# A recurrent state in two buffers, with one product per step moved from VectorE to GpSimd

### What does this kernel compute?

```python
def step(S, inp):
    logits_t, k_t, v_t, beta_t, q_t = inp
    _, idx = jax.lax.top_k(logits_t, TOP_K)
    mask = jnp.zeros_like(logits_t).at[rows, idx].set(1.0)
    sm = jax.nn.softmax(logits_t, axis=-1)
    uw = mask * sm
    uw = uw / (uw.sum(-1, keepdims=True) + 1e-08)
    kn = k_t / (jnp.linalg.norm(k_t, axis=-1, keepdims=True) + 1e-06)
    retrieved = jnp.einsum('bnij,bnj->bni', S, kn)
    delta = v_t - retrieved
    outer = delta[..., :, None] * kn[..., None, :]
    S_upd = jnp.tanh(beta_t[..., None] * S + outer)
    w = uw[..., None, None]
    S_new = (1.0 - w) * S + w * S_upd
    Sq = jnp.einsum('bnij,bj->bni', S_new, q_t)
    block_out = Sq * (Sq * jax.nn.sigmoid(Sq))
    out_t = jnp.einsum('bn,bnd->bd', sm, block_out)
    return (S_new, out_t)
```

### What was edited?

The state alternates between two buffers, the second of which takes the place of PRD; TH goes. As soon as the state of a step stands, ScalarE writes (1 - w) times it into the other buffer (`keep_state`). Tanh is taken in place in ZB, and ScalarE no longer scales it; VectorE's update is now ZB * w + the kept part. The product of the new state with the query is made by GpSimd, at the start of the next step; VectorE no longer makes it.

```diff
@@ -43,10 +43,10 @@
 C_END = C_EPS + 1
 
 
-PER_CELL = 167
+PER_CELL = 134
 CELL_SEMS = (
-    "scaled", "p_proj", "p_copied", "p_b", "p_bt", "p_ss", "p_norm", "p_lc", "p_le", "vq_copied", "p_beta",
-    "z_ready", "th_done", "w_ready", "sq_product", "sq_summed", "sq_reduced", "sq_ready", "sq_t", "bo_ready", "co_ready", "co_copied",
+    "scaled", "s_ready", "w_known", "kept", "p_proj", "p_copied", "p_b", "p_bt", "p_ss", "p_norm", "p_lc", "p_le", "vq_copied", "p_beta",
+    "z_ready", "th_done", "sq_product", "sq_summed", "sq_reduced", "sq_ready", "sq_t", "bo_ready", "co_ready", "co_copied",
     "f_var", "f_rstd", "f_xn", "f_tr", "f_xa", "f_q", "f_k", "f_v", "f_vt",
     "f_s", "f_m", "f_e", "f_t", "f_pc", "f_pv", "f_y", "f_yt", "f_yc", "f_pj", "f_x2",
     "h_var", "h_rstd", "h_xn", "h_tr", "h_xm", "h_lg", "h_c", "h_ex", "h_gate",
@@ -271,8 +271,8 @@
 
 
 
-        St = SC[:, 0:1024]
-        PRD, ZB, BS, TH, PQ = (SC[:, k * 1024:(k + 1) * 1024] for k in range(1, 6))
+        STATE = (SC[:, 0:1024], SC[:, 1024:2048])
+        PRD, ZB, BS, PQ = (SC[:, k * 1024:(k + 1) * 1024] for k in range(2, 6))
         CU = QM[:, 0, :].rearrange("p (s b) -> p s b", b=B)
         KN, VV = (HT[:, 0, 1024 + k * 512:1536 + k * 512].rearrange("p (s j) -> p s j", j=NS) for k in range(2))
         QQ, BT = (HT[:, 1, 1024 + k * 512:1536 + k * 512].rearrange("p (s j) -> p s j", j=NS) for k in range(2))
@@ -320,14 +320,28 @@
             sp.wait_ge(sig["stored"], 16 * UNITS)
 
         def cell_pool(pool):
+            def products(u, k):
+
+                pool.wait_ge(sig["sq_summed"], 1 + u * STEPS + k)
+                nc.gpsimd.tensor_tensor(v3(PQ), v3(STATE[(k + 1) % 2]), bi(QQ[:, k, :]),
+                                        ALU.mult).then_inc(sig["sq_product"], 1)
+
+            pool.wait_ge(sig["scaled"], 1)
             with pool.Fori(0, UNITS) as u:
                 pool.wait_ge(sig["p_ss"], u + 1)
                 nc.gpsimd.tensor_tensor(SM16[:, 1, :], SM16[:, 0, :], CST[:, C_HALF:C_HALF + STEPS],
                                         ALU.pow).then_inc(sig["p_norm"], 1)
                 pool.wait_ge(sig["f_var"], u + 1)
                 rstd_pow(RSTD[:, :], VE[:, :], TILES, sig["f_rstd"])
-                pool.wait_ge(sig["h_var"], u + 1)
-                rstd_pow(RSTD[:, :], VE[:, :], TILES, sig["h_rstd"])
+                for st in range(STEPS):
+                    if st >= 1:
+                        pool.wait_ge(sig["s_ready"], 2 + 2 * (u * STEPS + st))
+                        products(u, st - 1)
+                    if st == 10:
+                        pool.wait_ge(sig["h_var"], u + 1)
+                        rstd_pow(RSTD[:, :], VE[:, :], TILES, sig["h_rstd"])
+                pool.wait_ge(sig["s_ready"], 2 + 2 * (u * STEPS + STEPS))
+                products(u, STEPS - 1)
 
 
         def cell_act(act):
@@ -375,6 +389,15 @@
                     act.wait_ge(sig["m_hp"], u * (E * H1C) + e * H1C + c + 1)
                     nc.scalar.activation(HT[:, e % 2, c * TOK:(c + 1) * TOK], PB[2 * (e % 2) + c][:, :],
                                          ACT.Gelu).then_inc(sig["m_h"], 1)
+
+            def keep_state(u, st):
+
+                if st == 0:
+                    act.wait_ge(sig["w_known"], u + 1)
+                act.wait_ge(sig["s_ready"], 2 + 2 * (u * STEPS + st))
+                act.wait_ge(sig["sq_product"], 1 + u * STEPS + st)
+                nc.scalar.activation(STATE[(st + 1) % 2], STATE[st % 2], ACT.Copy,
+                                     scale=SM16[:, 6, st:st + 1]).then_inc(sig["kept"], 1)
 
             def before_tanh(u, st):
 
@@ -441,14 +464,11 @@
                 nc.scalar.activation(VV, RAW[:, :, NS:2 * NS], ACT.Copy)
                 nc.scalar.activation(QQ, RAW[:, :, 3 * NS:4 * NS], ACT.Copy).then_inc(sig["vq_copied"], 1)
                 for st in range(STEPS):
+                    keep_state(u, st)
                     before_tanh(u, st)
                     for h in range(2):
                         act.wait_ge(sig["z_ready"], 2 * (u * STEPS + st) + h + 1)
-                        nc.scalar.activation(rows(TH, h), rows(ZB, h), ACT.Tanh).then_inc(sig["th_done"], 1)
-                    for h in range(2):
-                        act.wait_ge(sig["th_done"], 2 * (u * STEPS + st) + h + 1)
-                        nc.scalar.activation(rows(TH, h), rows(TH, h), ACT.Copy,
-                                             scale=SM16[:, 4, st:st + 1]).then_inc(sig["w_ready"], 1)
+                        nc.scalar.activation(rows(ZB, h), rows(ZB, h), ACT.Tanh).then_inc(sig["th_done"], 1)
                     after_tanh(u, st)
                 act.wait_ge(sig["sq_ready"], u + 1)
                 nc.scalar.activation(TB[:, :], SQ[:, :, :].rearrange("p s i -> p (s i)"), ACT.Tanh,
@@ -547,7 +567,7 @@
 
             def sum_products(u, k):
 
-                pe.wait_ge(sig["sq_product"], u * STEPS + k + 1)
+                pe.wait_ge(sig["sq_product"], 2 + u * STEPS + k + 1)
                 if k % 2 == 0 and k > 0:
                     pe.wait_ge(sig["sq_reduced"], u * (STEPS // 2 - 1) + k // 2)
                 if k == 0:
@@ -669,7 +689,9 @@
             for w, c in ((WQKV[:, :], LN1_W), (WR1[:, :], LN2_W), (W1[:, 0:E * H1C * P], LN2_W)):
                 ch.done(V.tensor_scalar(w, w, vec(c), None, ALU.mult))
             dve.wait_ge(sig["g_rstd"], 1)
-            V.memset(St, 0.0).then_inc(sig["scaled"], 1)
+            dve.sem_inc(sig["s_ready"], 2)
+            dve.sem_inc(sig["sq_product"], 2)
+            V.memset(STATE[0], 0.0).then_inc(sig["scaled"], 1)
             dve.wait_ge(sig["scaled"], 1)
             start += ch.n
 
@@ -754,14 +776,9 @@
                 ch.reach(n)
                 n = ch.mark(V.tensor_reduce(SM16[:, 5, :], probs, AX, ALU.add))
                 ch.reach(m)
-                ch.done(V.tensor_scalar(SM16[:, 6, :], SM16[:, 4, :], -1.0, 1.0, ALU.mult, ALU.add))
+                V.tensor_scalar(SM16[:, 6, :], SM16[:, 4, :], -1.0, 1.0, ALU.mult, ALU.add).then_inc(sig["w_known"], 1)
                 ch.reach(n)
                 ch.done(V.tensor_scalar(SM16[:, 7, :], SM16[:, 5, :], 0.5, None, ALU.mult))
-
-            def products(u, k):
-
-                dve.wait_ge(sig["sq_summed"], 1 + u * STEPS + k)
-                V.tensor_tensor(v3(PQ), v3(St), bi(QQ[:, k, :]), ALU.mult).then_inc(sig["sq_product"], 1)
 
             def reduce_pair(u, k):
 
@@ -772,13 +789,13 @@
             def scan_step(u, ch, st, beside):
 
                 beside(0)
-                if st >= 1:
-                    ch.reach(ch.updated)
-                else:
+                if st == 0:
                     ch.settle()
                     dve.wait_ge(sig["p_beta"], u + 1)
-                m = ch.mark(V.tensor_tensor(v3(PRD), v3(St), bi(KN[:, st, :]), ALU.mult))
-                ch.done(V.tensor_tensor(v3(BS), v3(St), bj(BT[:, st, :]), ALU.mult))
+                dve.wait_ge(sig["s_ready"], 2 + 2 * (u * STEPS + st))
+                state, after = STATE[st % 2], STATE[(st + 1) % 2]
+                m = ch.mark(V.tensor_tensor(v3(PRD), v3(state), bi(KN[:, st, :]), ALU.mult))
+                ch.done(V.tensor_tensor(v3(BS), v3(state), bj(BT[:, st, :]), ALU.mult))
                 ch.reach(m)
                 m = ch.mark(V.tensor_reduce(RET[:, 0, :], v3(PRD), AX, ALU.add))
                 beside(1)
@@ -793,15 +810,12 @@
                 ch.reach(m)
                 for h in range(2):
                     V.tensor_tensor(rows(ZB, h), rows(ZB, h), rows(BS, h), ALU.add).then_inc(sig["z_ready"], 1)
-                if st >= 1:
-                    products(u, st - 1)
                 beside(4)
-                if st >= 1:
-                    dve.wait_ge(sig["sq_product"], u * STEPS + st)
+                dve.wait_ge(sig["kept"], u * STEPS + st + 1)
                 for h in range(2):
-                    dve.wait_ge(sig["w_ready"], 2 * (u * STEPS + st) + h + 1)
-                    ch.updated = ch.mark(V.scalar_tensor_tensor(rows(St, h), rows(St, h), SM16[:, 6, st:st + 1],
-                                                                rows(TH, h), ALU.mult, ALU.add))
+                    dve.wait_ge(sig["th_done"], 2 * (u * STEPS + st) + h + 1)
+                    V.scalar_tensor_tensor(rows(after, h), rows(ZB, h), SM16[:, 4, st:st + 1], rows(after, h),
+                                           ALU.mult, ALU.add).then_inc(sig["s_ready"], 1)
 
             def maxima(u, c, j):
                 dve.wait_ge(sig["f_s"], u * 24 + 3 * c + j + 1)
@@ -914,10 +928,7 @@
                 prep(u, ch)
                 for st in range(STEPS):
                     scan_step(u, ch, st, beside_step(u, ch, st))
-                add_expert(u, E - 1, (0, 1))
-                ch.reach(ch.updated)
-                products(u, STEPS - 1)
-                add_expert(u, E - 1, (2, 3))
+                add_expert(u, E - 1, range(TILES))
                 dve.wait_ge(sig["m_acc"], 1 + u * E + E)
```

### What did one profiled run look like?

How to read it: one execution, slowest core, us unless ns; L and a number is a source line. 1 busy time by engine, 2 the same in 40 slices (tenths; PEclk the granted TensorE clock), 3 DMA queues, 4 the chain that set the end, 5 groups by cost and what they waited for, 6 DMA issues and landing times.

```text
span 4724.5 us, 67499 instructions
## 1 busy us (share of the span) xinstructions
PE 3970.4 (84%) x23076; PEld 3095.3 (66%) x23076; DVE 3490.1 (74%) x6414; ACT 2147.9 (45%) x4922; POOL 123.1 (3%) x85
## 2 busy tenths in 40 slices
PE   4337999999989798887979879797988979888797
PEld 1115777777768576766867667586766757676675
DVE  8993222222238988888898898988889898898885
ACT  2222444444445454454545545454444545455452
POOL 0000000000000000000000000000000000000000
PEclk7668999999987887778777786877778777787777
DMA  2000000000000000000000000000000000000001
GB/s 64 0 0 18 0 0 0 0 0 0 0 18 1 1 1 1 1 1 1 1 1 1 1 2 1 1 1 1 1 1 1 1 1 1 1 1 1 1 1 36
DMA packets 13719, 20.08 MB, mean 4 GB/s; under 512 B 920, under 2 KB 10816, under 8 KB 12864
## 3 DMA queue, kind: packets, MB, share of 16 engines
q1 hardware_dynamic: 13376, 15.91, 1.1%
HBM read 11.72 MB, written 4.19 MB: 3 GB/s over the span
## 4 chain that ended last, share of the span: by engine, by line
issue 41%; PE 38%; DVE 18%; ACT 2%; POOL 2%; DVEq 0%; DMA 0%; POOLq 0%; SPq 0%; ACTq 0%
PE PB L557 10%; PE PB L489 6%; PE PB L516 6%; PE PB L500 5%; DVE NSC L783 3%; PE PB L512 3%; PE PB L482 3%; DVE SC L764 2%; DVE SC L803 2%; DVE SC L795 2%; PE PB L485 1%; DVE SC L780 1%; PE PB L576 1%; DVE RX L834 1%; POOL SM L325 1%
## 5 line engine op out<-in xcount | busy, mean ns | idle before, releaser
L557 PE MATMUL PB<-SC,CST 128*128 128x128 f32 x4096 | 750.2, 359 | 78.1 <-DVE SC L764 78.1
L557 PEld LDWEIGHTS PB<-SC,CST 128*128 128x128 f32 x4096 | 709.1, 268 | 135.6 <-issue 74.3
L1332 DVE SCALAR_TENSOR_TENSOR X<-PB,GATE,X 128x128 f32 (+1 forms) x512 | 144.2, 345 | 628.2 <-PE PB L1123 628.2
L1017 ACT ACTIVATE HT<-PB,CST 128x512 f32<-128x512 f32 x512 | 347.1, 689 | 498.9 <-PE PB L1088 497.2
L1123 PEld LDWEIGHTS PB<-W,HT 128*128 128x128 f32 x4096 | 478.9, 194 | 40.6 <-issue 38.3
L355 ACT ACTIVATE W<-PB,NM 128x128 f32<-128x128 f32 (+1 forms) x1024 | 418.0, 422 | 159.7 <-DVE NM L809 159.4
L365 ACT ACTIVATE W<-PB 128x512 f32<-128x512 f32 x384 | 229.9, 603 | 562.3 <-PE PB L516 328.9
L1123 PE MATMUL PB<-W,HT 128*128 128x128 f32 x4096 | 483.6, 278 | 0.0
L1088 PE MATMUL PB<-SC,W 128*128 128x512 f32 x1024 | 461.4, 596 | 0.0
L447 ACT ACTIVATE SC<-SC 128x512 f32<-128x512 f32 x512 | 301.3, 629 | 285.2 <-DVE SC L795 285.2
L576 PE MATMUL PB<-W,HT 128*128 128x128 f32 x2048 | 297.7, 307 | 113.0 <-DVE RX L834 98.5
(11 more groups left out here) (261 smaller groups left out, 5900.9 us busy)
## 6 DMA issues: line engine op xcount, KB each, us to landing
W<-in_W SPq DMA_DIRECT2D x2, 2048.0 KB
out<-X SPq DMA_DIRECT2D x16, 256.0 KB, 2.3
W<-in_W1b SPq DMA_DIRECT2D x1, 1024.0 KB
W<-in_W2b SPq DMA_DIRECT2D x1, 1024.0 KB
X<-in_x SPq DMA_DIRECT2D x1, 512.0 KB, 4.6
WC<-in_WC SPq DMA_DIRECT2D x1, 264.0 KB
WA<-in_WA SPq DMA_DIRECT2D x1, 256.0 KB, 2.6
CST<-in_CST SPq DMA_DIRECT2D x1, 234.5 KB, 2.9
```

What stands on the lines that cost most here:

```text
L557: last = nc.tensor.matmul(PB[7][:, (k % 2) * P:(k % 2 + 1) * P].rearrange("p (i l) -> p i l", l=4), ident, pq[:, :, 4 * m:4 * m + 4], star ...
L1017: nc.scalar.activation(HT[:, e % 2, c * TOK:(c + 1) * TOK], PB[c][:, :], ACT.Relu, bias=CST[:, C_B1 + k:C_B1 + k + 1]).then_inc(sig["b_h"], 1)
```

### How fast was the old version?

| | |
|---|---|
| time, median of 3 (lowest to highest) | 4715.32 us (4709.27 to 4716.77) |
| span of the profiled execution | 4724.5 us |
| TensorE (PE) busy | 3970.4 us, 84% |
| VectorE (DVE) busy | 3490.1 us, 74% |
| ScalarE (ACT) busy | 2147.9 us, 45% |
| GpSimd (POOL) busy | 123.1 us, 3%, in 85 instructions |

### What happened to the run time?

The kernel now needs 3.4% more time.

The changed kernel takes 4875.52 us (median of 4 runs, 4868.22 to 4889.11) against 4716.05 us of the kernel before (here the median of 4 runs, 4709.27 to 4740.36): a ratio of 1.0337, 95% interval 1.0304 to 1.037, so 159.5 us slower. The prediction had said slower, by 64 us at 4780 us; the time lies just above its range, which ended at 4870 us.

What follows compares the result with a forecast made beforehand. VectorE was taken to bound eight steps per unit, TensorE the middle ones. A net loss of 0.5 us per VectorE-bound step, 8 x 16 x 0.5 = 64 us, gave 4780 us, range 4595 to 4870 us.

Steps and rivals of the forecast that it cites:

- the two engines would get in each other's way: At the start of a VectorE-bound step, GpSimd's product and VectorE's first two products, reading the same state, disturb each other.
- VectorE loses some 1.7 us per step, 0.5 more than it saves: VectorE-bound steps: loss of 1.7 us each, a guess between 0 and 2.7; 8 x 16 x 0.5 = 64 us slower.
- eight steps of each unit: The steps counted as VectorE-bound, two early and six in the second half; only there VectorE's work reaches the end.
- The sum: Net loss over VectorE-bound steps: 8 steps x 16 units x 0.5 us = 64 us slower.
- The two early steps: Two of the eight steps per unit counted as VectorE-bound, beside the six that carry the second half.
- GpSimd's product itself: Product with the query on GpSimd: 1.45 us average of small operations plus 1.22 us for the data, estimated 2.7 us.
- is released by the same update as VectorE's two first products of the next step: Start of a step: GpSimd's product starts with VectorE's two back-to-back products of 1.22 us each, reading the same state.
- the gap of about 2.35 us takes it up: TensorE-bound steps mid-unit: VectorE's 2.35 us wait for the scores, in a 13.27 us step, absorbs the disturbance.
- the other VectorE-bound ones: Steps where VectorE sets the time, eight per unit; one example takes 10.34 us with VectorE busy throughout.
- ScalarE trades two scalings for one copy and has room: ScalarE in each step: two scalings go, one copy comes, and it has room; no time was given for it.
- the engines do not disturb each other: Strongest rival, VectorE-bound steps: 125 of the 156 us saved stay, about 4590 us; faster was given 0.40.

### Why was the prediction right in kind and wrong in size?

**The main cause.** The change is slower by 159.5 us because GpSimd's product of the state with the query, which reads SBUF, and VectorE's operations with two SBUF inputs hold each other up: VectorE's 1.22 us products take 3.2 to 3.4 us when GpSimd is ahead of them. With the product back on VectorE and the rest of the change kept the kernel took 4746.76 us, 129 us less (138 us when each is taken against the kernel before as measured beside it). With GpSimd writing constants at the same place, and reading nothing, it took 4679.71 us in one run, and no such product of VectorE exceeded 1.23 us.

**Right: the two engines would get in each other's way.** A product of the same state on GpSimd that nobody reads, made in two halves and added to the kernel with the product on VectorE, made that kernel 122 us slower (4868.6 us). Neither the new waits nor the sum on TensorE behind the product are needed for the loss.

**The step that failed, by its size: "VectorE loses some 1.7 us per step, 0.5 more than it saves", in eight steps of each unit.** The sum made 8 x 0.5 = 4.0 us per unit of it, 64 us in all; the unit grew by 9.0 us. In steps 10 to 14 the net loss was 1.0 us per step (58.65 against 53.55 us for five), twice the 0.5 of the sum. Both of its parts were off. VectorE's rows there became 2.0 us longer per step instead of 1.7, because VectorE loses nearly all of GpSimd's 2.35 us where the two meet head on (3.37 - 1.22 = 2.15 us). And of the 1.22 us saved only 0.97 reached the step: with GpSimd only writing, these five steps took 48.69 us, 4.86 less than before. The two early steps that the sum counted did grow (from 20.68 to 22.22 us together), but steps 4 to 9 became shorter by more than that, so their loss cannot be followed to the end of the unit. What putting the product back on VectorE returned, 129 us, is 16 units of 8.05 us: 4.8 us in steps 10 to 14, 2.1 us at the end of the unit and 1.1 us in the ten steps ahead. GpSimd's product itself was estimated well: 2.7 us forecast, 2.36 us alone and 2.61 us on the mean with its own waiting.

**In part wrong: the product on GpSimd "is released by the same update as VectorE's two first products of the next step".** That held for 62 of the 256 products. The other 194 still waited for TensorE's sum of the product before (1937.9 of the 2457.9 us that GpSimd was idle ahead of them), began 2.0 to 7.4 us after the update (medians by step), and met the outer product or the difference instead, or nothing that they could hold up. In steps 10 to 14 the loss came to 1.9 to 2.2 us in each step all the same, so the sum was spared by luck.

**Mostly right, and flattered by the clock: in the TensorE-bound steps "the gap of about 2.35 us takes it up".** Steps 1 to 9 of a unit took 110.92 us before and 110.42 us after. That alone shows little, since VectorE's rows grew there by 11.9 us per unit and the products that left had taken 11.0 us. Letting GpSimd only write shows it: this takes the 11.9 us away, and steps 1 to 9 became 1.3 us shorter on the mean (109.07 us), while in steps 10 to 14 taking 10.1 us away made them 10.0 us shorter. The first fence below has steps 0 to 3 and 4 to 9 of two units of the kernel before, the second of one unit of the kernel after (stretch in us, its length, TensorE busy and its matmuls, granted clock as a share of full speed, DMA share, GB/s).

```profile
3669.30:3711.90 42.60, 41.52 (x184) 0.69 0.00 1
3711.90:3786.50 74.60, 72.50 (x438) 0.76 0.00 1
...
2433.50:2474.30 40.80, 38.48 (x183) 0.75 0.00 1
2474.30:2554.30 80.00, 79.31 (x438) 0.69 0.00 1
```

```profile
2484.10:2530.00 45.90, 41.50 (x185) 0.69 0.00 1
2530.00:2604.40 74.40, 73.18 (x437) 0.75 0.00 1
```

TensorE is busy nearly throughout steps 4 to 9 in all three. The clocks are means of its two levels (1.2 and 2.4 GHz). The first unit before and the one after had nearly the same clock, and their ten steps took 117.2 and 120.3 us; the second unit before, at the lower clock in its longer stretch, took 120.8 us. Over 15 units the ten steps took 117.0 to 117.3 us before and 120.0 to 120.3 us after where the mean clock was 0.725 or more. So at a like clock they lost 3 us per unit. The mean lost only 1.1 us because seven of the 15 units before the change met the lower clock and three after it; the prediction had no term for that, and why it was so was not tried.

**Left out: the end of a unit.** There the last product is on the chain that ends the unit: sum on TensorE, product, sum, reduce. VectorE's took 1.23 us there and GpSimd's 2.34 us. Step 15 and the end grew from 21.21 to 23.73 us, 16 x 2.5 = 40 us, and fell back to 21.59 us with the product on VectorE. The longer product accounts for 1.1 of the 2.5 us; the difference in step 15, which GpSimd's product held up, for 0.8 us more. The sum had counted that step like the other VectorE-bound ones, without the longer chain behind it.

**Left out: the order in ScalarE's queue.** "ScalarE trades two scalings for one copy and has room" looked at busy time alone. In step 0 the copy of the old state stands ahead of the copies that the attention waits for, and itself waits for the weights that VectorE makes last in its preparation. TensorE's wait ahead of the first projections rose from 11.0 to 41.0 us in all. With that one copy moved behind them it was 11.0 us again, and the time 4843.23 us, 32 us less than the change by the medians (18 us by the profiled spans, 42 us when each is taken against the kernel before as measured beside it). This cost does not simply add to the first one: with the copy left ahead but the product back on VectorE, the ten steps took 117.4 to 118.5 us in units whose mean granted clock was 0.725 or more, close to the 117.0 to 117.3 us of before, although step 0 was as long as after the change (11.03 us).

**The strongest rival, "the engines do not disturb each other", about 4590 us**, did not come about. Where the disturbance was taken away by letting GpSimd only write, the kernel took 4679.71 us, so even then the forecast of this rival was too fast: that run saved 4.9 us per unit in steps 10 to 14, and still carries the later start of TensorE in step 0 (10.94 against 9.38 us) and a longer end of the unit (22.81 against 21.21 us).

### What carries over to other kernels?

Before an elementwise operation with SBUF inputs is moved from VectorE to GpSimd, look at what VectorE does meanwhile: if it is operations with two SBUF inputs, VectorE can pay nearly GpSimd's whole duration (here 2.15 of 2.35 us for 1.22 us saved), and only VectorE's reductions and its operations on PSUM ran beside it for nothing here. Ask where in the stage the saved time lay on the path at all; here it did in steps 10 to 15 of the 16. When two kernels are compared stage by stage, put the granted clock beside each stage: the means over units of unequal clock showed 1.1 us here where 3 us were lost at a like clock. And when a copy is put at the head of an engine's queue, count what stands behind it while it waits, not only how busy the engine is.

### What did the runs show of the hardware that was not expected?

- Between two VectorE instructions that stand back to back, GpSimd gets its turn: its product, released together with them, took 3.38 us (1.0 us more than the 2.36 us alone, put down to standing), came in between VectorE's first and second product, and the second took 3.37 us.
- Cut into two halves of 512 elements, the same work on GpSimd held VectorE up by 1.06 us instead of 2.15 us, since VectorE's next product ran ahead of the second half, and that half fell under a row sum.
- Filling 128 x 1024 float32 took GpSimd 0.95 us and lengthened none of VectorE's products. One small row was longer beside it: 11 overlapping `tensor_scalar` of 128 x 4 took 0.56 us in the median against 0.17 us alone, and each of them ended 0.02 us after the fill did. So a fill can hold VectorE up as well, though not in its products; which access of that row met the fill was not tried.
